# A two-layer transformer kernel: the set-up is put in another order, keys are projected ahead of queries, and the first stack load is split in three

## The chip, the cores and the metric

The kernel runs on one core of a Trainium2 chip, as one launch. The metric is the device time of the whole program in microseconds (us), less is better. A profiled execution also has a span, from its first to its last instruction.

The engines are TensorE (PE; its weight loads are PEld), VectorE (DVE), ScalarE (ACT), GpSimd (POOL) and SyncE (SP). Each runs its own list of instructions in order and waits on semaphores. SP's list holds nearly all DMAs; ACT issues a few.

## The reference

The input x is 8 sequences of 512 tokens with 256 channels. Two layers are computed, each an attention to a context of the same length and a feed-forward part:

```
x = x + attention_0(layernorm(x), context, mask)     # 16 heads of 16 channels
x = x + ffn_0(layernorm(x))                          # router keeps 4 of 16 blocks, relu
x = x + attention_1(layernorm(x), context)           # no mask
x = x + ffn_1(layernorm(x))                          # gelu

attention(q, c): softmax((q Wq + bq)(c Wk + bk)^T / 4) (c Wv + bv) Wo + bo
```

The mask is an integer array of 512 x 512, all ones in these inputs. A query row that the mask closes to all keys must get equal weights, so its scores are made zero: the kernel multiplies layer 0's queries by `rowany`, which is 1 where a row has any open key.

## The kernel before

**Runs, groups, steps.** A run is one sequence in one layer: `r` is 0 to 15, layer 0 for `r < 8`. Its 16 heads make four groups of four, `g` is 0 to 63. All engines walk through the same steps `t`, of 8 slots `s`; step `t` computes the scores of group `t`, the second scores and the exponentials of group `t-2`, and so on. What belongs to a run stands at fixed steps from `4r`: `STATS` -4 (statistics and normalising of x), `TURN` -3 (x turned on TensorE), `PROJ` -2 (projections of query and key), `VAL` 0 (value projection, halves in steps `4r` slot 2 and `4r+1` slot 6), `OUT` 8. For run 0 the steps before `t = 0` are the set-up.

**Projections and the stack.** A run's query and key are made in two pairs, `m = 0, 1`, of 8 heads. `project(r, m, kind)` has `kind` 0 for the query (weights `wq` times the turned x, `xnT`) and 1 for the key (`wk` times the context `cT`). It fills one PSUM bank; ACT copies it to `q32` with the bias (`projected`); GpSimd's `parts` splits it into an upper and a lower 16-bit half (`qhl`), for a query of layer 0 after the product with `rowany`. `q32` and `qhl` are used again by the next one. SP writes the halves to an image in DRAM, three DMAs each (`rows_out`), and when all six of a pair have landed reads the stack back from it (`rows_in`: two DMAs, 768 KB). The stack has 48 rows for each of two heads, and the scores are products of its query part and its key part. Before any score, GpSimd fills a row of the stack with a constant, and `v_sb` with ones.

In a step `PROJ + m`, slot 0 holds the query and slot 4 the key. The context `cT` has one buffer: SP's `load_c(r)` (line 337) in step `PROJ - 1` waits for run `r-1`'s last key projection and for its last value projection, in slot 6 of that same step. TensorE waits on `c_in` for it at the first key projection of a run.

**Set-up before the first score.** SP issues, in this order: x of run 0, the mask, `wq`, `wk`, the context, four small loads of biases, then the weights and biases needed later, and x of run 1. VectorE makes the statistics of x, then from the mask `keep`, `kept`, `rowany`, `maskT` (nine steps counted in `setup_v`). TensorE sums `keep` over keys for `rowany` (line 697) after the turns of x, and counts all kept entries with a one-column product (line 700). GpSimd makes small constants, normalises x, then the memsets of stack and `v_sb` (`constants_second`), then the bias `bo` added to x (`add_bias`); `spread` and `penT` (`constants_third`) come in step 1. The query's first `parts` waits for all nine mask steps.

**What sets the order.** Two loops write each engine's list; a turn table (`slot_turns`, `turn_tables`) counts the PSUM banks' fills and drains so that the waits are constants.

Of the kernel before, what the change touches and what calls it, by code (L numbers as in the profile page):

```python
# [34 lines left out]
def merged(nc, ins, out, B, S, D, FF):  # L35
# [67 lines left out]

    V_SLOTS, O_SLOTS = (2, 6), (6, 2)

# [31 lines left out]
    def slot_turns(t, s):  # L137
# [14 lines left out]
        for m in range(2):  # L152
            r = at_step(t, PROJ + m)
            if r is not None and s in (0, 4):
                yield ("p", r, m, s // 4), "act", 1
# [65 lines left out]
    with ExitStack() as ctx:  # L221
# [30 lines left out]
        half = sb("half", [P, TB], F32)  # L252
        q32 = sb("q32", [P, S], F32)
# [44 lines left out]
        wqk_in, wv_in, wo_in, bqk_in = sem("wqk_in"), sem("wv_in"), sem("wo_in"), sem("bqk_in")  # L298
# [6 lines left out]
        img_w, stk = sem("img_w"), [sem("stk0"), sem("stk1")]  # L305
# [3 lines left out]
        dld, recd, rsc, otd = sem("dld"), sem("recd"), sem("rsc"), sem("otd")  # L309
        setup_g, setup_v, setup_p = sem("setup_g"), sem("setup_v"), sem("setup_p")  # L310
# [4 lines left out]
        G_IDENT, G_ONES, G_ROWS, G_ALL, V_SETUP = 5, 7, 9, 13, 9  # L315
# [15 lines left out]
        def _(sp):  # L331
# [5 lines left out]
            def load_c(r):  # L337
                if r > 0:
                    sp.wait_ge(kfilled, KF["p", r - 1, 1, 1] + 1)
                    sp.wait_ge(qfilled, QF["v", r - 1, 1] + 1)  # L340
                b = r % B
                sp.dma_start(cT[:, :, :], ctxT[:, :, b * S:(b + 1) * S]).then_inc(c_in, 16)

            def load_wqk(l):
                if l > 0:
                    sp.wait_ge(kfilled, KF["p", B - 1, 1, 1] + 1)
                sp.dma_start(wq[:, :, :], ins["wq"][l].rearrange("(k p) c -> p k c", p=P)).then_inc(wqk_in, 16)
                sp.dma_start(wk[:, :, :], ins["wk"][l].rearrange("(k p) c -> p k c", p=P)).then_inc(wqk_in, 16)
# [37 lines left out]
            def rows_in(n):  # L386
# [31 lines left out]
            load_wqk(0)  # L418
            load_c(0)
            for l in range(2):  # L420
                sp.dma_start(bqk[:, l, 0:4:2], ins["bq"][l].rearrange("(m p) -> p m", p=P),
                             allow_slow_non_contiguous=True).then_inc(bqk_in, 16)
                sp.dma_start(bqk[:, l, 1:4:2], ins["bk"][l].rearrange("(m p) -> p m", p=P),
                             allow_slow_non_contiguous=True).then_inc(bqk_in, 16)
# [10 lines left out]
            for t in range(T_FIRST + 1, T_LAST + 1):  # L435
# [4 lines left out]
                for m in range(2):  # L440
                    r = at_step(t, PROJ + m + 1)
                    if r is not None:
                        rows_out(2 * r + m, 1)
# [10 lines left out]
                for m in range(2):  # L454
                    r = at_step(t, PROJ + m)
                    if r is not None:
                        rows_out(2 * r + m, 0)
# [10 lines left out]
                if t == TB * B + PROJ - 2:  # L468
                    load_wqk(1)
# [15 lines left out]
        def _(pe):  # L485
# [15 lines left out]
            def query_scores(g, qt, pair, masked):  # L501
                if qt == 0 and pair == 0 and g % 2 == 0:
# [143 lines left out]
            def step(t, masked):  # L646
                for s in range(8):
# [16 lines left out]
                    for m in range(2):  # L664
                        r = at_step(t, PROJ + m)
                        if r is not None and s in (0, 4):
                            project(r, m, s // 4)
# [24 lines left out]
            for t in range(T_FIRST, PROJ):  # L692
# [6 lines left out]
            pe.wait_ge(setup_v, 3)  # L699
            pe.matmul(ps_o[:, 0:1], onesf, kept[:, :], start=True, stop=True).then_inc(setup_p, 1)  # L700
            for t in range(PROJ, 0):
                step(t, False)
            pe.wait_ge(setup_v, V_SETUP)
            pe.wait_ge(setup_g, G_ROWS)
# [11 lines left out]
        def _(act):  # L716
# [27 lines left out]
            def projected(r, m, kind):  # L744
                u = 4 * r + 2 * m + kind
# [43 lines left out]

            act.wait_ge(bqk_in, 16 * 4)  # L790
            for t in range(T_FIRST, T_LAST + 1):
# [6 lines left out]
                for s in range(8):  # L798
# [5 lines left out]
                    for m in range(2):  # L804
                        r = at_step(u // 8, PROJ + m)
                        if r is not None and u % 8 in (0, 4):
                            projected(r, m, u % 8 // 4)
# [27 lines left out]
        def _(dve):  # L835
# [7 lines left out]
            def values(r, half_):  # L843
                dve.wait_ge(qfilled, QF["v", r, half_] + 1)
                if half_ == 0:
                    dve.wait_ge(bv_in, 16 * (layer_of(r) + 1))
                    dve.wait_ge(setup_g, G_ROWS)
# [121 lines left out]
        def _(pool):  # L969
# [13 lines left out]
            def constants_second():  # L983
                k_rows = stack[:, :, :].bitcast(F32).rearrange("p (a k t) c -> p a k (t c)", k=2, t=4)[:, :, 1, :]
                pool.memset(k_rows, MAX_SCALE_TWICE).then_inc(setup_g, 1)
                pool.memset(v_sb[:, :, :, :].rearrange("p a h w -> p (a h w)"), 1.0).then_inc(setup_g, 1)
                pool.wait_ge(setup_g, G_ROWS)

            def constants_third():
                pool.memset(spread[:, :], 1.0).then_inc(setup_g, 1)  # L990
                pool.memset(penT[:, :, :].rearrange("p a s -> p (a s)"), 0.0).then_inc(setup_g, 1)
                pool.wait_ge(setup_g, G_ONES + 4)
                width = FF // NB
                pool.affine_select(out=spread[:, :], in_=spread[:, :], compare_op=ALU.is_ge, fill=0.0,
                                   base=0, pattern=[[1, FF]], channel_multiplier=-width).then_inc(setup_g, 1)
# [172 lines left out]
```

## Time and profile before

| | us |
|---|---|
| median of 3 runs | 1390.28 (1389.57 to 1391.27) |
| the profiled execution | 1390.4 |
| its span | 1388.3 |
| PE busy | 1296.0 (93%) |
| DVE busy | 846.7 (61%) |
| ACT busy | 787.5 (57%) |
| POOL busy | 592.6 (43%) |
| first score (line 508) starts at | 38.45 |
| GpSimd's first `parts` (line 1053) starts at | 21.55 |

Busy times are unions of an engine's instructions; register, branch, semaphore and DMA-issuing instructions are not counted. The trace has all instructions of one execution with their start, and says for idle time of an engine which instruction or transfer ended it. A row of the timeline merges instructions of one kind that follow each other.

### The profile page before, as it was taken

What the parts mean: (1) busy time and instruction counts of PE and PEld (TensorE: products, weight loads), DVE (VectorE), ACT (ScalarE), POOL (GpSimd) and SP (SyncE); (2) the same over time, 40 slices, a digit from 0 to 9 for tenths busy, and PEclk for the clock granted to TensorE, in tenths of its full rate; (3) what the DMA queues carried; (4) which work ended last, traced back from release to release, by engine and by line L of the source; (5) the groups of instructions that cost most, each with busy time, mean ns of one, the idle gap of its engine ahead of it and who ended that gap; (6) DMA issues with size and microseconds to landing.
All of it is one profiled execution on the core that took longest, in us unless ns stands there. A gap on an engine that the chain in (4) does not pass through costs nothing. (4 is left out here: it accounts for less than half of the span.)

```text
span 1388.3 us, 22400 instructions
## 1 busy us (share of the span) xinstructions
PE 1296.0 (93%) x7670; PEld 625.3 (45%) x7670; DVE 846.7 (61%) x1601; ACT 787.5 (57%) x1490; POOL 592.6 (43%) x707
## 2 busy tenths in 40 slices
PE   3799999999999999999999999999999999999998
PEld 1322335444454544445444444323233233888887
DVE  3887866465565655655565565678778784344442
ACT  1277675555545555555555555576767778444443
POOL 6454453635436454454534543334433203543440
PEclk8699999999999999999999999999999999999999
DMA  5454542322413224232141321435435331000000
GB/s 153 95 130 134 136 121 62 88 48 84 101 55 89 44 74 102 64 89 50 63 100 47 90 59 53 100 105 146 125 89 123 107 83 56 26 30 16 31 16 31
DMA packets 107251, 111.62 MB, mean 80 GB/s; under 512 B 19840, under 2 KB 86144, under 8 KB 107136
## 3 DMA queue, kind: packets, MB, share of 16 engines
q1 hardware_dynamic: 95872, 93.11, 26.9%
q10 hardware_dynamic: 11264, 17.05, 3.6%
q8 instruction: 64, 1.05, 0.3%
q14 instruction: 51, 0.42, 0.1%
HBM read 63.21 MB, written 46.66 MB: 79 GB/s over the span
## 5 line engine op out<-in xcount | busy, mean ns | idle before, releaser
L841 DVE TENSOR_REDUCE nmax<-ps 128x1 bf16<-128x512 f32 x1024 | 652.7, 687 | 388.0 <-PE ps L508 386.4
L721 ACT ACTIVATE probs<-ps 128x512 f32<-128x512 f32 x1024 | 551.5, 597 | 430.6 <-PE ps L523 428.9
L537 PE MATMUL ps_o<-probs,v_sb 128*32 128x512 f32 x2048 | 272.9, 604 | 10.1 <-ACT oraw L754 6.4
L640 PE MATMUL ps<-w,hT 128*128 128x256 f32 x1536 | 244.7, 293 | 15.1 <-DVE x_sb L894 6.7
L640 PEld LDWEIGHTS ps<-w,hT 128*128 128x128 f32 x1536 | 201.3, 188 | 94.0 <-issue 71.7
L508 PE MATMUL ps<-stack 48*128 48x512 f16 x1024 | 216.6, 384 | 21.7 <-DMA stack<-img 16.4
L622 PE MATMUL ps<-xnTf,w 128*128 128x512 f32 x768 | 207.9, 406 | 4.5 <-ACT probs L721 3.4
L523 PE MATMUL ps<-stack 49*128 49x512 f16 x1024 | 203.5, 386 | 4.6 <-ACT probs L721 3.8
L523 PEld LDWEIGHTS ps<-stack 49*128 49x128 f16 x1024 | 49.8, 93 | 315.7 <-issue 168.4
L622 PEld LDWEIGHTS ps<-xnTf,w 128*128 128x128 f32 x768 | 134.7, 188 | 50.8 <-issue 17.7
L773 ACT ACTIVATE h<-ps,b 128x512 f32<-128x512 f32 x128 | 88.3, 690 | 97.3 <-PE ps L622 77.0
L886 DVE TENSOR_TENSOR hT<-h,hT 128x512 fp32r<-128x512 f32 x64 | 60.2, 940 | 127.2 <-ACT hT L778 127.2
L1080 POOL CAST hT<-h 128x512 fp32r<-128x512 f32 x64 | 39.0, 609 | 193.2 <-ACT h L773 193.2
L1056 POOL CAST qhl<-q 128x512 f16<-128x512 f32 x64 | 39.0, 610 | 153.9 <-ACT q L748 150.5
L1022 POOL TENSOR_SCALAR rstd<-mv 128x4 f32<-128x4 f32 x32 | 7.7, 242 | 188.5 <-DVE mv L876 188.5
L508 PEld LDWEIGHTS ps<-stack 48*128 48x128 f16 x1024 | 57.1, 95 | 62.2 <-DMA stack<-img 17.2
L1082 POOL TENSOR_TENSOR hT<-h,hT 128x512 fp32r<-128x512 f32 x64 | 81.3, 1270 | 5.2
L1065 POOL TENSOR_TENSOR oT<-num,rbc 128x512 f32<-128x512 f32 x32 | 40.9, 1278 | 94.3 <-DMA num<-oscr 94.3
L1058 POOL TENSOR_TENSOR qhl<-q,qhl 128x512 f16<-128x512 f32 x64 | 74.1, 1158 | 5.1
L1035 POOL TENSOR_SCALAR xn<-x_sb,rstd 128x256 f32<-128x256 f32 x128 | 73.7, 588 | 5.5 <-issue 5.3
L537 PEld LDWEIGHTS ps_o<-probs,v_sb 128*32 128x32 f32 x2048 | 41.1, 108 | 59.4 <-issue 24.1
L575 PE MATMUL ps<-wv,cT 128*128 128x256 f32 x256 | 66.5, 405 | 0.0
(81 smaller groups left out, 1074.5 us busy)
## 6 DMA issues: line engine op xcount, KB each, us to landing
img<-qhl SPq DMA_DIRECT2D x192, 128.0 KB
stack<-img SPq DMA_DIRECT2D x64, 384.0 KB, 5.9
oscr<-oraw ACTq DMA_DIRECT2D x64, 256.0 KB, 3.9
cT<-in_ctx SPq DMA_DIRECT2D x16, 512.0 KB, 3.7
rbc<-rscr SPq DMA_DIRECT2D x32, 256.0 KB
num<-oscr SPq DMA_DIRECT2D x32, 256.0 KB
x_sb<-in_x SPq DMA_DIRECT2D x8, 512.0 KB, 4.7
wraw<-in_L_ffn_w SPq DMA_DIRECT2D x32, 128.0 KB, 3.6
```

The lines of the kernel that those rows point to most:

```text
L508: last = pe.matmul(out_ap, stack[rows, q, qt * P:(qt + 1) * P], stack[rows, k, :], start=True, stop=not masked)
L523: last = pe.matmul(out_ap, stack[rows, k, kt * P:(kt + 1) * P], stack[rows, q, :], start=True, stop=not masked)
L537: last = pe.matmul(ps_o[32 * j:32 * (j + 1), :], v_sb[:, r % 2, kt * H + (g % TB) * G + j, :], probs[:, n % 3, j, :], start=(kt == 0), sto ...
L575: last = pe.matmul(bank[:, tt * D:(tt + 1) * D], cT[:, k, at], wv[:, k, :], start=(k == 0), stop=(k == KT - 1))
L622: last = pe.matmul(bank, w1[:, a, k, c * P:(c + 1) * P], xnTf[:, r % 2, b, k, :], start=(m == 0), stop=(r >= B and m == 5))
L640: last = pe.matmul(ps_y[:, tt // 2, tt % 2, :], hT[:, c % 2, a, tt * P:(tt + 1) * P], w2[:, b, c, :], start=(c == 0 and m == 0 and tt % 2 ...
L721: act.activation(probs[:, e % 3, j, :], ps[:, BANK["e", g, kt, j], :], ACT.Exp, scale=1.0 / DH**0.5).then_inc(kdrained, 1)
L773: act.activation(h32[:, :], ps[:, BANK["h", r, c], :], ACT.Relu if r < B else ACT.Gelu, bias=b1[:, layer_of(r), c:c + 1]).then_inc(kdraine ...
L841: dve.tensor_reduce(nmax[:, g % 2, c:c + 1], ps[:, BANK["s", g, qt, pair, a], :], AX_X, ALU.max).then_inc(qdrained, 1)
L1035: pool.tensor_scalar(xn[:, tt, :], x_sb[:, rows_of(r) + tt, :], rstd[:, 2, tt:tt + 1], rstd[:, 1, tt:tt + 1], ALU.add, ALU.mult).then_inc( ...
L1058: pool.tensor_tensor(qhl[:, kind, 1, :], q32[:, :], qhl[:, kind, 0, :], ALU.subtract).then_inc(qlo, 1)
L1082: pool.tensor_tensor(hT[:, c % 2, 1, :], h32[:, :], hT[:, c % 2, 0, :].bitcast(F32), ALU.subtract).then_inc(hlo, 1)
```

## The change

- SP keeps x, the mask and `wq` at its head; `wk`, the context of run 0 and the four bias loads go to the head of ACT's list, and ACT then runs a small exponential, `warm`, whose result nobody uses.
- Everywhere slot 0 of a projection step now holds the key and slot 4 the query (`project_at`). In the set-up the key of run 0's first pair stands alone, in step `STATS`, slot 4, ahead of the turns of x. `load_c` keeps its place and its waits. The waits for `wq` and `wk` are apart.
- TensorE's mask sums stand ahead of the turns of x, and the count behind the first query projection.
- `rows_out` writes the key first. The first pair's keys are read into the stack as soon as their three image DMAs have landed (`first_keys_in`, two DMAs); its queries follow in four, two for group 0 and two for group 1. Group 0 waits for its four DMAs (`stk_first`), group 1 for the rest.
- GpSimd's memset of the stack, of `spread` and `penT` and one affine select stand ahead of the normalising of x; the second affine select and the first half of `v_sb` behind the key's parts; the second half of `v_sb` and run 0's bias add in step 0.
- The first query's `parts` waits for `rowany` alone (`V_ROWANY`, 3 of the 9 mask steps).

```diff
+    def project_at(t, s):
+        if (t, s) == FIRST_KEYS:
+            return 0, 0, 1
+        for m in range(2):
+            r = at_step(t, PROJ + m)
+            if r is not None and s in (0, 4) and (r, m, s) != (0, 0, 0):
+                return r, m, 1 - s // 4
+        return None
+    FIRST_KEYS = (STATS, 4)
...
             def rows_out(n, kind):
                 m = n % 2
-                sp.wait_ge(qlo, 2 * n + kind + 1)
-                if kind == 0:
+                sp.wait_ge(qlo, 2 * n + 2 - kind)
+                if kind == 1:
                     need(sp, stk[(n + 1) % 2], 32 * ((n - 1) // 2 + 1), n)
...
+                if n == 0:
+                    for h0, arrived in ((0, stk_first), (2, stk[0])):
+                        for a in range(2):
+                            sp.dma_start(stack[64 * a:64 * a + QROWS, h0:h0 + 2, :],
+                                         img[0, 0].rearrange("(t a) r c -> a r t c", a=2)[a][:, h0:h0 + 2, :]).then_inc(arrived, 16)
+                    return
...
+            def first_keys_in():
+                sp.wait_ge(img_w, 48)
+                for a in range(2):
+                    sp.dma_start(stack[64 * a:64 * a + QROWS, 4:8, :],
+                                 img[0, 1].rearrange("(t a) r c -> a r t c", a=2)[a]).then_inc(stk_first, 16)
...
             def query_scores(g, qt, pair, masked):
-                if qt == 0 and pair == 0 and g % 2 == 0:
+                if qt == 0 and pair == 0 and g == 0:
+                    pe.wait_ge(stk_first, 64)
+                if qt == 0 and pair == 0 and (g == 1 or g % 2 == 0 and g > 0):
                     pe.wait_ge(stk[(g // 2) % 2], 32 * (g // 4 + 1))
...
             def project(r, m, kind):
                 if m == 0 and kind == 0:
-                    pe.wait_ge(wqk_in, 32 * (layer_of(r) + 1))
+                    pe.wait_ge(wq_in, 16 * (layer_of(r) + 1))
                     pe.wait_ge(kdrained, KD["x", r, 1] + 1)
                 if m == 0 and kind == 1:
+                    pe.wait_ge(wk_in, 16 * (layer_of(r) + 1))
                     pe.wait_ge(c_in, 16 * (r + 1))
...
-                    for m in range(2):
-                        r = at_step(t, PROJ + m)
-                        if r is not None and s in (0, 4):
-                            project(r, m, s // 4)
+                    if project_at(t, s) is not None:
+                        project(*project_at(t, s))
...
+            act.dma_start(wk[:, :, :], ins["wk"][0].rearrange("(k p) c -> p k c", p=P)).then_inc(wk_in, 16)
+            act.dma_start(cT[:, :, :], ctxT[:, :, 0:S]).then_inc(c_in, 16)
...
+            act.wait_ge(setup_g, 1)
+            act.activation(warm[:, :], half[:, :], ACT.Exp).then_inc(warmed, 1)
...
-                    if u == 0:
-                        pool.wait_ge(setup_v, V_SETUP)
+                    if n == 0:
+                        pool.wait_ge(setup_v, V_ROWANY)
                     pool.tensor_tensor(q32[:, :], q32[:, :], rowany[:, :], ALU.mult).then_inc(rowd, 1)
```

GpSimd's list in the set-up, first before. `rstd` and `xn` belong to the normalising of x, `q` and `qhl` to the parts, `bo_b` to the bias add.

```order
L980 MEMSET probs 128x128
L1022 TENSOR_SCALAR rstd<-mv 128x4 [waits mvd,setup_g]
L1024 TENSOR_SCALAR rstd<-mv 128x4
L1026 TENSOR_TENSOR rstd<-rstd,half 128x4 [waits var1]
L1035 TENSOR_SCALAR xn<-x_sb,rstd 128x256 [waits rsd,negd]
L1035 TENSOR_SCALAR xn<-x_sb,rstd 128x256 x3
L985 MEMSET stack 128x3x1024
L986 MEMSET v_sb 128x4096
L1045 TENSOR_TENSOR x_sb<-x_sb,bo_b 128x1024 [waits xnd,bo_in,setup_g]
L1053 TENSOR_TENSOR q<-q,rowany 128x512 [waits setup_v,kdrained]
L1056 CAST qhl<-q 128x512 [waits rowd]
L1058 TENSOR_TENSOR qhl<-q,qhl 128x512 [waits qhi]
```

And after:

```order
L1013 MEMSET probs 128x128
L1019 MEMSET stack 128x3x1024 [waits setup_g]
L1020 MEMSET spread 128x1024
L1021 MEMSET penT 128x1024
L1023 AFFINE_SELECT spread<-spread 128x1024 [waits setup_g]
L1057 TENSOR_SCALAR rstd<-mv 128x4 [waits mvd]
L1059 TENSOR_SCALAR rstd<-mv 128x4
L1061 TENSOR_TENSOR rstd<-rstd,half 128x4 [waits var1]
L1070 TENSOR_SCALAR xn<-x_sb,rstd 128x256 [waits rsd,negd]
L1070 TENSOR_SCALAR xn<-x_sb,rstd 128x256 x3
L1091 CAST qhl<-q 128x512 [waits kdrained]
L1093 TENSOR_TENSOR qhl<-q,qhl 128x512 [waits qhi]
```

The memsets of `stack`, `spread` and `penT` moved ahead of the first `rstd`, and the first parts behind `xn` are the key's, two rows without `rowany`; the memset of `v_sb` and the bias add no longer stand between `xn` and them.

TensorE's list around the first projection of run 1, in the copy of the loop without a mask, before. `wv,cT` is run 0's last value projection, `ps<-stack` are scores.

```order
L575 MATMUL ps<-wv,cT 128x256 [waits qdrained]
L575 MATMUL ps<-wv,cT 128x256 x3
L508 MATMUL ps<-stack 128x512 [waits qdrained]
L508 MATMUL ps<-stack 128x512 [waits kdrained]
L523 MATMUL ps<-stack 128x512 [waits qdrained,mdm0]
L523 MATMUL ps<-stack 128x512 [waits qdrained]
L508 MATMUL ps<-stack 128x512 [waits qdrained,stk1]
L508 MATMUL ps<-stack 128x512 [waits qdrained]
L564 MATMUL ps<-xnT,wq 128x512 [waits qdrained,kdrained,wqk_in]
L564 MATMUL ps<-xnT,wq 128x512
```

And after:

```order
L602 MATMUL ps<-wv,cT 128x256 [waits qdrained]
L602 MATMUL ps<-wv,cT 128x256 x3
L534 MATMUL ps<-stack 128x512 [waits qdrained]
L534 MATMUL ps<-stack 128x512 [waits kdrained]
L549 MATMUL ps<-stack 128x512 [waits qdrained,mdm0]
L549 MATMUL ps<-stack 128x512 [waits qdrained]
L534 MATMUL ps<-stack 128x512 [waits qdrained,stk1]
L534 MATMUL ps<-stack 128x512 [waits qdrained]
L591 MATMUL ps<-cT,wk 128x512 [waits qdrained,c_in,wk_in]
L591 MATMUL ps<-cT,wk 128x512
```

The same number of rows stands between the value projection and the first projection; the first one is now the key's, and the wait for the context (`c_in`) moved to it.

## Rows read from the trace of the kernel before

**Rows 1.** Busy time by stretch: us, then PE, PEld, DVE, ACT, POOL, clock, DMA.
```profile
200.00:875.00 675.00, 660.77 (x3851) 311.35 (x3843) 390.77 (x794) 369.67 (x710) 315.90 (x360) 1.00 0.29 74
```

**Rows 2.** Timeline of the set-up: start, us, engine, line, instruction, idle before and releaser.
```profile
2.03 0.20 POOL L980 MEMSET probs<- 128x128 f32 x1
...
4.79 1.41 DVE L869 BATCH_NORM_STATS2 stat<-x_sb 128x6 f32<-128x256 f32 x4 [4.79 <-DMA x_sb<-in_x]
...
6.80 0.24 POOL L1022 TENSOR_SCALAR rstd<-mv 128x4 f32<-128x4 f32 x1 [4.57 <-DVE mv L876]
...
7.65 1.23 DVE L919 TENSOR_SCALAR probs<-probs 128x2048 bf16<-128x2048 int32 x1 [1.04 <-DMA probs<-in_mask_1x1xSxS_if]
...
9.10 2.17 POOL L1035 TENSOR_SCALAR xn<-x_sb,rstd 128x256 f32<-128x256 f32 x4 [0.18 <-POOL rstd L1026]
...
10.34 2.10 PE L552 MATMUL ps<-ident_sb,xn 128*128 128x128 f32 x8 [10.34 <-POOL xn L1035]
...
11.21 2.66 POOL L985 MEMSET stack<- 128x3072 f32 x1
...
12.23 1.70 PE L697 MATMUL ps_o<-probs 128*128 128x512 bf16 x4
...
12.81 1.07 ACT L733 COPY xnT<-ps 128x512 f32<-128x512 f32 x2
...
14.96 1.96 PE L564 MATMUL ps<-xnT,wq 128*128 128x512 f32 x4
...
16.96 0.69 ACT L748 ACTIVATE q<-ps,bqk 128x512 f32<-128x512 f32 x1 [3.08 <-PE ps L564]
...
17.40 2.66 POOL L1045 TENSOR_TENSOR x_sb<-x_sb,bo_b 128x1024 f32<-128x1024 f32 x1
```

**Rows 3.** The same timeline, from the first parts to the first score.
```profile
21.55 1.15 POOL L1053 TENSOR_TENSOR q<-q,rowany 128x512 f32<-128x512 f32 x1 [1.50 <-DVE kept_all L929]
...
24.64 4.47 SPq L384 DMA_DIRECT2D img<-qhl  x6
...
26.15 1.15 POOL L1058 TENSOR_TENSOR qhl<-q,qhl 128x512 f16<-128x512 f32 x1
...
31.64 0.86 SPq L392 DMA_DIRECT2D stack<-img  x2
...
38.45 1.46 PE L508 MATMUL ps<-stack 48*128 48x512 f16 x6 [16.38 <-DMA stack<-img]
```

**Rows 4.** Timeline of GpSimd in steps 0 and 1.
```profile
47.98 0.24 POOL L1022 TENSOR_SCALAR rstd<-mv 128x4 f32<-128x4 f32 x1 [11.71 <-DVE mv L876]
...
53.75 1.04 POOL L994 TENSOR_SCALAR_AFFINE_SELECT spread<-spread 128x1024 bf16<-128x1024 bf16 x1
```

**Rows 5.** DMAs by line (KB, us to landing); context loads; instructions on the context (ns).
```profile
wraw<-in_L_ffn_w SPq DMA_DIRECT2D x32, 128.0 KB, 3.6
...
DMA to landing us min/median/max: 3.6/3.7/7.4
...
L575 PE MATMUL ps<-wv,cT x256: 379/379/796, 39.8 to 1133.8; 128*128 128x256 f32 x128
```

**Rows 6.** Timeline: context load and first projection of runs 1, 2 and 4.
```profile
60.76 0.37 SPq L342 DMA_DIRECT2D cT<-in_ctx  x1
...
62.09 1.96 PE L564 MATMUL ps<-xnT,wq 128*128 128x512 f32 x4 [0.31 <-DVE nmax L841]
...
111.56 0.38 SPq L342 DMA_DIRECT2D cT<-in_ctx  x1
...
114.08 1.96 PE L564 MATMUL ps<-xnT,wq 128*128 128x512 f32 x4 [0.53 <-ACT probs L721]
...
116.39 1.08 ACT L721 ACTIVATE probs<-ps 128x512 f32<-128x512 f32 x2 [1.94 <-PE ps L523]
...
238.82 0.40 SPq L342 DMA_DIRECT2D cT<-in_ctx  x1
...
242.13 1.88 PE L564 MATMUL ps<-xnT,wq 128*128 128x512 f32 x4
```

More of the change, by code:

```diff
@@ L417, in _ @@
             sp.dma_start(mraw, ins["maskT"].rearrange("(k p) q -> p k q", p=P)).then_inc(m_in, 16)
[L418 to L424, printed above, removed]
+            load_wq(0)
             load_bo(0)
@@ L456, in _ @@
                     if r is not None:
-                        rows_out(2 * r + m, 0)
+                        rows_out(2 * r + m, 1)
+                        if (r, m) == (0, 0):
+                            first_keys_in()
                 g = group_at(t, OE_LAG)
@@ L468, in _ @@
                 if t == TB * B + PROJ - 2:
-                    load_wqk(1)
+                    load_wq(1)
+                    load_wk()
                 if t == TB * (B - 1) + TURN + 1:
@@ L663, in step @@
                         turn("x", "a", r, s // 4)
-                    for m in range(2):
-                        r = at_step(t, PROJ + m)
-                        if r is not None and s in (0, 4):
-                            project(r, m, s // 4)
+                    if project_at(t, s) is not None:
+                        project(*project_at(t, s))
                     r = ffn_at(t, F_TURN, -1)
@@ L691, in _ @@
             pe.wait_ge(setup_g, G_IDENT)
-            for t in range(T_FIRST, PROJ):
+            for t in range(T_FIRST, TURN):
                 step(t, False)
@@ L698, in _ @@
             last.then_inc(setup_p, 1)
-            pe.wait_ge(setup_v, 3)
+            for t in range(TURN, PROJ + 1):
+                step(t, False)
+            pe.wait_ge(setup_v, V_ROWANY)
             pe.matmul(ps_o[:, 0:1], onesf, kept[:, :], start=True, stop=True).then_inc(setup_p, 1)
-            for t in range(PROJ, 0):
+            for t in range(PROJ + 1, 0):
                 step(t, False)
             pe.wait_ge(setup_v, V_SETUP)
-            pe.wait_ge(setup_g, G_ROWS)
             kept_count = pe.value_load(kept_all[0:1, 0:1], min_val=0, max_val=S * S)
@@ L788, in penalty_rows @@
                 act.copy(penT[0:NB, r % 2, :], ps[:, BANK["n", r], :].bitcast(BF16)[0:NB, 0:S]).then_inc(kdrained, 1)
+            act.dma_start(wk[:, :, :], ins["wk"][0].rearrange("(k p) c -> p k c", p=P)).then_inc(wk_in, 16)
+            act.dma_start(cT[:, :, :], ctxT[:, :, 0:S]).then_inc(c_in, 16)
+            for l in range(2):
+                act.dma_start(bqk[:, l, 0:4:2], ins["bq"][l].rearrange("(m p) -> p m", p=P),
+                              allow_slow_non_contiguous=True).then_inc(bqk_in, 16)
+                act.dma_start(bqk[:, l, 1:4:2], ins["bk"][l].rearrange("(m p) -> p m", p=P),
+                              allow_slow_non_contiguous=True).then_inc(bqk_in, 16)
+            act.wait_ge(setup_g, 1)
+            act.activation(warm[:, :], half[:, :], ACT.Exp).then_inc(warmed, 1)
             act.wait_ge(bqk_in, 16 * 4)
@@ L803, in _ @@
                     u = 8 * t + s - 1
[L804 to L807, printed above, removed]
+                    if project_at(u // 8, u % 8) is not None:
+                        projected(*project_at(u // 8, u % 8))
                     r = ffn_at(u // 8, F_TURN + 1, 0)
@@ L1085, in _ @@
             constants_first()
+            constants_second()
             for t in range(T_FIRST, T_LAST + 1):
@@ L1089, in _ @@
                         hidden_halves(*F_AT[8 * t + s - 1])
-                    for m in range(2):
-                        r = at_step(t, PROJ + m)
-                        if r is not None and s in (1, 5):
-                            parts(r, m, s // 4)
+                    u = 8 * t + s - 1
+                    if project_at(u // 8, u % 8) is not None:
+                        parts(*project_at(u // 8, u % 8))
                     r = at_step(t, STATS)
@@ L1096, in _ @@
                         normalise("a", r)
-                    if t == STATS and s == TB:
-                        constants_second()
-                    if t == 1 and s == TB:
+                    if t == TURN and s == 0:
                         constants_third()
+                        value_ones(0)
+                    if t == 0 and s == 0:
+                        value_ones(1)
+                        add_bias("a", 0)
                     r = at_step(t, TURN)
-                    if r is not None and s == TB:
+                    if r is not None and r > 0 and s == TB:
                         add_bias("a", r)
```

46 lines of the change are left out of this document (25 added, 21 removed).

## The prediction, as it was written before the changed kernel ran

> **What bounds the kernel now.** I read the busy time by stretch first. From 200 to 875 us TensorE is busy for 660.8 of 675 us [rows 1]: whatever makes it wait there makes the kernel longer. Then I read the timeline of the set-up: the first score starts at 38.45 us, and TensorE had stood idle for 16.4 us before it until the stack landed [rows 3]. What is saved there moves all that follows, since nothing later hangs on a clock of its own. Last I looked at what the change does again in each of the 16 runs, which is the order of the first two projections; there the timeline has, for each run, the issue of the context load and the first projection behind it [rows 6].
>
> **The set-up, step by step.** Times are from the start of the span.
>
> Loads. Before, all ride on SP's queue: x has landed at 4.8, the mask at 7.65, so the mask's 1,024 KB took 2.86 us behind x [rows 2], about 2.8 us per MB. Now the key weights and the context, 768 KB together (2.1 us at that rate), ride on ACT's queue beside them. x lands between 4.8 (they cost it nothing) and 6.9 (all of them go ahead); I take 6.2, two loaded queues treated alike (x's 512 KB with another 512 KB beside it). The context then lands at about 7.6, when 1.5 MB are through as with the mask before, and the mask 2.1 later, at 9.7.
>
> The Trainium skill (DMA: Bandwidth & Descriptors, section Queues, rings and completion order) speaks against the second queue: each DMA engine takes turns between the queues that have work for it. No row here shows two loaded queues at once; the rule gives the 9.0 us of gain below, whereas loads that don't disturb each other would give 10.6 (the statistics and the mask come earlier, the query's parts end at 20.0) and a forecast of 1392.9.
>
> GpSimd. It is free at 2.2 before [rows 2]. The stack's memset (2.66) now stands ahead of the tokens, as do two memsets of 1,024 columns, 0.9 each by the same rate, and an affine select of 1.04 [rows 2, 4]: free at 7.7. The statistics of x came 2.0 after its landing (4.79 to 6.80), so at 8.2, the later of the two. Normalising took from 6.80 to 11.27 [rows 2], 4.5: done at 12.7 instead of 11.3. The moved memsets thus cost nothing as long as x lands after 5.7.
>
> TensorE. The key projection starts at 7.6; it took 1.96 in the set-up before [rows 2]; a matmul of the value projection takes 379 ns at the upper clock level and 796 at most [rows 5], so I allow twice that for an engine that has just begun: done at 11.5. The mask is compared from 9.7 (1.23), its column sums (1.70) run to 13.2, the turns of x (2.10) to 15.3, the copy of their second half (0.5) to 15.8, the query projection (1.96) to 17.8, its copy on ACT (0.69) to 18.5 [rows 2].
>
> Parts. The query's parts waited before for the whole mask: they started at 21.55, behind the last mask operation, and were out at 24.64, 3.1 us; without the row mask's product (1.15) they take 1.9 [rows 3]. Now the key's parts run at 12.7 to 14.6, then the second affine select and half of the memset of v (2,048 columns, 1.8) to 17.4; the query's parts wait for 18.5 and end at 21.6. The rest of the mask needs the 7.6 us it had behind the sums (13.9 to 21.5 [rows 2, 3]), so it is done at 20.8, well ahead of the first score.
>
> Image and stack. The key's parts ended at 27.30 and the stack load was issued at 31.64 [rows 3]: 4.3 for the image. The stack load took 6.8 to the first score (768 KB). Now the keys' half of the stack is on its way from 18.9, so at worst there at 25.7; behind the query's image (21.6 + 4.3 = 25.9) the first score waits for 192 KB only. A quarter of the bytes costs between 1.7 (a quarter of 6.8) and 6.8; the nearest row is the feed-forward weights' 128 KB with 3.6 [rows 5], which I take. First score at 29.5: **9.0 us earlier**, of them 3.0 because the query's parts end at 21.6 and not at 24.6, 2.7 because the key's parts no longer follow them, 3.2 from the smaller load. With all bounds on their good sides it is about 12, with the bad ones about 5.
>
> The same page of the Trainium skill (section Anatomy of one DMA) fits a DMA as about 2.0 us plus its bytes at 436 GB/s, on another issue path. That puts the 192 KB at 2.4 us, the forecast at 1393.3; but it also gives 3.8 us for the 768 KB that took 6.8 here, so the row decides.
>
> What the new cover must hide. The second pair's parts come at 25.9 (image free) to about 31.6; the other half of v's memset (1.8) and the bias add (2.66) follow, to 36.1. The next user, run 1's normalising, began 9.5 us after the first score [rows 3, 4], so now at 39.0: hidden, with 2.9 us to spare. ACT's issues and its early table load fall into time in which it waits for TensorE anyway. Groups 0 and 1 then go on as before, limited by the row maxima.
>
> **The other 15 runs.** Before, a run's query projection came first, and the key projection four slots later. Now the key projection is first, and it reads the context. The load of run r's context still waits for the last value projection of run r-1, and TensorE comes to the first projection soon after. The load takes 3.6 to 3.7 us after the first one [rows 5]. Run 1: issued at 60.76, landed at about 64.5, while the projection started at 62.09 [rows 6]: it will wait 2.4. Run 2: issued at 111.56, projection at 114.08, 2.52 apart: a wait of 1.2; runs 3 and 12 to 15 have the same shape, so 6 x 1.2 = 7.1. Run 4: 238.82 and 242.13, 3.31 apart: 0.4; runs 5 to 11 are alike, 8 x 0.4 = 3.1. Sum 12.6. Behind a wait the projection takes 1.96 and not 1.88 [rows 6], 0.08 more in the 8 runs that had none: 0.6. So **13.2 us of new waits**.
>
> Do they add up in full? Queued behind the waiting projection are the next scores, and ACT and VectorE live on them: after run 2's projection ACT had already waited 1.94 us for TensorE [rows 6], so there is no stock of filled banks to live from, and in runs 4 to 11 TensorE has 2% of idle time in all. I take all of it; the other end is half, 6.6. The second parts of a pair are now the query's, 1.15 longer in the first 8 runs, so the stack lands that much later; in the whole trace before, TensorE waits for a stack once, at the start, so I add nothing, with up to 1 us for runs 1 and 2, where steps are short.
>
> **The sum.** -9.0 + 13.2 = +4.2 us. The profiled execution took 1390.4 (span 1388.3), the median of the runs is 0.1 lower: 1394.5 us.
>
> **Rivals.**
> - Even: the gain is at its upper end (x undisturbed, clock level up early, load near 1.7): -12 + 13.2 = +1.2, 1391.5; or a third of the waits is taken up elsewhere, 1390.1. For it: the split load and the two queues have no row of their own. 0.22.
> - Faster: the waits at the first projection are taken up. Place: the slots behind it, where TensorE itself waited, 0.53 before run 2's projection and later for ACT's drains. If those waits shrink by what the new ones cost, only the gain is left: 1381.5. From 7.0 us on (53% of the new waits hidden) the kernel is faster by more than 0.2%. Against it: ACT runs dry there. 0.09.
> - Much slower: the set-up gains only 5 or less, since the first stack load, with the keys' load and the other half around it on the same engines, takes as long as the whole did: +8.2, 1398.6. For it: 6.8 us is the only row of a stack load in the set-up. 0.11.
> - The forecast's own case, +2.8 to +7.5: 0.58.
>
> **How the numbers follow.** A measurement of this kernel can tell about 0.2%, 2.8 us, from no change. Slower than 1393.1: the forecast's case and the much slower one, 0.69. Within: 0.22. Faster than 1387.5: 0.09. The forecast's own range is 1393.1 to 1398; for 8 in 10 I go down to 1388.8, through the even case and a wait that is half hidden, and up to 1398.5.
>
> **What would show it.** In the new trace the first score should start near 29.5 (26 to 33), with TensorE idle before it until the stack; the key projection of runs 1 to 15 should be preceded by a wait for the context, 2.4, 1.2 and 0.4 us by shape, 13 in all, and the query projections by none. The value projections should stand about 9 us ahead of before in run 0, 4 ahead after run 3, level after run 11 and 4 behind at the end. I am wrong if no wait for the context shows, if these waits show and the lead at run 15 is still there, or if the first score starts after 34 or before 26.

## The result, and the profile after

The changed kernel takes 1402.31 us (1400.91 to 1404.94, four runs), the kernel before beside it 1390.42; the ratio is 1.0088 [1.007, 1.0105]. It is slower, as forecast, but by 11.9 us and not by 4.1, and outside the range that was given.

| | before | after |
|---|---|---|
| the profiled execution, us | 1390.4 | 1400.9 |
| its span | 1388.3 | 1398.8 |
| PE busy | 1296.0 | 1303.0 |
| first score starts at | 38.45 | 30.76 |
| last value projection ends at | 1134.18 | 1144.65 |

The timeline of the set-up (start, us, engine, line, instruction, idle time before it and what ended that) answers to [rows 2, 3]:

```profile
5.62 1.41 DVE L902 BATCH_NORM_STATS2 stat<-x_sb 128x6 f32<-128x256 f32 x4 [5.62 <-DMA x_sb<-in_x]
...
9.21 3.75 PE L591 MATMUL ps<-cT,wk 128*128 128x512 f32 x4 [9.21 <-DMA cT<-in_ctx]
...
9.57 3.12 POOL L1070 TENSOR_SCALAR xn<-x_sb,rstd 128x256 f32<-128x256 f32 x4 [0.19 <-POOL rstd L1061]
...
12.75 1.91 PE L722 MATMUL ps_o<-probs 128*128 128x512 bf16 x4
...
14.71 0.69 ACT L774 ACTIVATE q<-ps,bqk 128x512 f32<-128x512 f32 x1 [8.66 <-DMA bqk<-in_L_xattn_wk_b]
...
15.46 1.00 POOL L1091 CAST qhl<-q 128x512 f16<-128x512 f32 x1 [2.76 <-ACT q L774]
...
16.52 1.96 PE L591 MATMUL ps<-xnT,wq 128*128 128x512 f32 x4 [0.82 <-ACT xnT L759]
...
18.52 0.69 ACT L774 ACTIVATE q<-ps,bqk 128x512 f32<-128x512 f32 x1 [2.14 <-PE ps L591]
...
18.89 1.80 POOL L1033 MEMSET v_sb<- 128x2048 f32 x1
...
20.66 1.15 POOL L1088 TENSOR_TENSOR q<-q,rowany 128x512 f32<-128x512 f32 x1
...
22.56 1.15 POOL L1093 TENSOR_TENSOR qhl<-q,qhl 128x512 f16<-128x512 f32 x1
...
23.74 1.80 SPq L398 DMA_DIRECT2D img<-qhl  x3
...
28.02 1.74 SPq L409 DMA_DIRECT2D stack<-img  x4
...
30.76 1.46 PE L534 MATMUL ps<-stack 48*128 48x512 f16 x6 [8.63 <-ACT q L774]
```

The first score stands 7.69 us earlier. Two rows are to be seen. ACT's copy of the first keys (14.71) waits for a bias load, 1.75 us after the projection that it reads has ended (9.21 + 3.75). And GpSimd has no gap from 15.46 to the query's product: the keys' parts, the affine select and the memset of `v_sb` end at 20.69, while the query has been copied since 19.21. So the late bias moves the query's parts. (The last row names the ACT copy as releaser; the two loads that group 0's queries wait for landed at 30.11 and 30.72.)

The key projections of runs 1, 2, 3, 5, 12 and 14 in the same view, for [rows 6]:

```profile
56.38 3.38 PE L591 MATMUL ps<-cT,wk 128*128 128x512 f32 x4 [3.07 <-DMA cT<-in_ctx]
...
111.13 1.96 PE L591 MATMUL ps<-cT,wk 128*128 128x512 f32 x4 [1.88 <-DMA cT<-in_ctx]
...
168.38 3.65 PE L591 MATMUL ps<-cT,wk 128*128 128x512 f32 x4 [1.88 <-DMA cT<-in_ctx]
...
329.31 1.96 PE L591 MATMUL ps<-cT,wk 128*128 128x512 f32 x4 [0.23 <-issue]
...
920.45 1.96 PE L591 MATMUL ps<-cT,wk 128*128 128x512 f32 x4 [1.68 <-DVE nmax L874]
...
1034.63 2.94 PE L591 MATMUL ps<-cT,wk 128*128 128x512 f32 x4 [1.72 <-DMA cT<-in_ctx]
```

Every key projection waits for its context now; where the row names another releaser, the context still landed within 0.1 us ahead of the start (920.36 for the row at 920.45). Over runs 1 to 15 these waits sum to 15.9 us; the query projections that stood there before had 3.5, so 12.4 are new. Three of the six take 3.38, 3.65 and 2.94 us instead of 1.96. The busy time by stretch (us, then PE, PEld, DVE, ACT, POOL, granted clock, DMA share, GB/s) shows why; the last row answers to [rows 1]:

```profile
168.40:171.80 3.40, 3.40 (x4) 1.04 (x4) 0.29 (x5) 0.00 (x0) 2.76 (x6) 0.51 0.15 52
1035.40:1038.80 3.40, 3.40 (x12) 0.72 (x14) 0.22 (x1) 0.65 (x2) 0.00 (x0) 0.51 0.00 0
...
200.00:875.00 675.00, 658.40 (x3828) 310.46 (x3821) 391.74 (x792) 367.45 (x706) 315.44 (x359) 1.00 0.28 73
```

Behind the waits of runs 3 and 14 TensorE works at the lower of its two clock levels for 3.4 us. A third such stretch lies at 55.84, in run 1's wait and behind it. The kernel before has none between 61.4 us, where the last one from its set-up ends, and its last microseconds. From 200 to 875 us the clock is full, and TensorE is busy for 2.4 us less than before, which is what the short waits there sum to.

The lead of after over before, at the end of each run's last value projection, says where the time went:

| run | 0 | 1 | 2 | 3 | 11 | 13 | 14 | 15 |
|---|---|---|---|---|---|---|---|---|
| lead, us | 8.1 | 4.3 | 2.95 | -0.1 | -4.4 | -6.75 | -9.4 | -10.5 |

Run 2 loses 1.35, just its new wait (1.88 less 0.53). Runs 3 and 14, with a stretch at the lower level, lose 3.05 and 2.68 for new waits of 1.35 and 1.19. Runs 4 to 11 lose 4.3 together for waits that sum to 2.35.

### The profile page after: what moved, and what is told of

It is laid out like the page before. It is cut to its first block and busy times, and to the rows that moved or that the text cites. A ratio compares the mean times of both kernels' runs of the same rounds, so it can differ in the third digit from the quotient of the medians.

```text
span 1398.8 us, 22405 instructions
## 1 busy us (share of the span) xinstructions
PE 1303.0 (93%) x7670; PEld 627.1 (45%) x7670; DVE 847.6 (61%) x1601; ACT 787.7 (56%) x1491; POOL 593.3 (42%) x708
## 3 DMA queue, kind: packets, MB, share of 16 engines
q8 instruction: 64, 1.05, 0.3%
## 5 line engine op out<-in xcount | busy, mean ns | idle before, releaser
L591 PE MATMUL ps<-cT,wk 128*128 128x512 f32 x128 | 68.9, 664 | 25.1 <-DMA cT<-in_ctx 19.5
```

The costliest lines, as they stand in the source:

```text
L591: last = pe.matmul(bank, (wq, wk)[kind][:, k, m * P:(m + 1) * P], xnT[:, k, :] if kind == 0 else cT[:, k, :], start=(k == 0), stop=(k == K ...
```

## The experiments

**Which part costs what.** First the two parts of the change alone. `q_first` keeps the changed set-up and gives back the old order in runs 1 to 15 (the places that count the turns follow):

```diff
             if r is not None and s in (0, 4) and (r, m, s) != (0, 0, 0):
-                return r, m, 1 - s // 4
+                return r, m, 1 - s // 4 if r in (0,) else s // 4
```

> The changed kernel, but runs 1 to 15 project the query first and the key second, as before; run 0 and the set-up stay changed. Theory (context wait): all of the loss comes from TensorE's waits for the context at the first key projection of runs 1 to 15 and from clock falls behind them; the set-up's lead of 7.7 us at the first score then stays to the end: 1390.4 - 7.7 = 1382.7, within 1.5. Rival (set-up): the new set-up itself costs something in the steps behind it, by DMA traffic or a disturbed clock: the lead shrinks after run 0 and the time is 1386 or more.

Measured: 1382.84 us (1382.64 to 1385.89), ratio 0.9952 [0.9938, 0.9966]. No key projection of runs 1 to 15 waits, the first score stands at 30.19, and there is no stretch at the lower level after the set-up's. The set-up's gain reaches the end nearly whole: 8.3 us at the first score, 7.7 between the medians.

`before_keys` is the other half, the kernel before with keys first in runs 1 to 15:

```diff
-                yield ("p", r, m, s // 4), "act", 1
+                yield ("p", r, m, s // 4 if r == 0 else 1 - s // 4), "act", 1
...
-                            project(r, m, s // 4)
+                            project(r, m, s // 4 if r == 0 else 1 - s // 4)
```

> The kernel before with one part of the change alone: runs 1 to 15 project the key first; the set-up is the old one. Context wait: 15 waits that sum to about 13.7 us plus up to three stretches of 3.4 us at the lower clock level, about 1.5 us each: 1404 to 1409, and the trace shows the waits and the query projections without any. Rival (set-up): under 1396, since the loss would belong to the set-up.

Measured: 1409.61 us, ratio 1.0135 [1.0119, 1.015]: 19 us for the order alone, as much as lies between `q_first` and the change (19.5). So the two parts add up, and the order's price is 19, not 13.

**Which runs cost it.** In `keys_4_11` keys are first in runs 0 and 4 to 11 only, in `keys_long` in runs 0 to 3 and 12 to 15 (the same line, with these runs in the list).

> The changed kernel with the key first in runs 0 and 4 to 11 only, where the wait for the context is 0.2 to 0.4 us; the query first in the others. Context wait: 8 short waits with what hangs on them, 4.3 us in the changed kernel's trace: 1382.7 + 4.3 = 1387.0, and no fall of the clock in the middle, so little scatter. Rival (order): the key's place costs by itself, through parts and stack, in every run alike: 8/15 of 18.2, 1392.4.

> The changed kernel with the key first in runs 0, 1 to 3 and 12 to 15 only, where the wait for the context is 1.6 to 3.1 us. Context wait with clock falls: waits 9.3 us and falls behind some of them, 14.3 us in the changed kernel's trace: 1397, with a scatter of some us that goes with the granted clock. Context wait without the clock mattering: 1392. Rival (order): 7/15 of 18.2, 1391.2.

Measured: 1386.99 us (1385.81 to 1388.27), 4.15 above `q_first`, and 1398.09 us (1394.93 to 1399.25), 15.25 above it; together 19.4, the whole price. In `keys_4_11` the eight waits sum to 2.3 us, so 1.8 us come beside them, some 0.23 for each wait, and there is no stretch at the lower level behind the set-up. In `keys_long` one of 10.24 us stands at run 1, and stretches of 3.41 us stand behind the waits of runs 2 (1.96) and 12 (1.67); its runs go with the mean granted clock, from 1394.93 us at 0.989 to 1398.45 and 1399.25 at 0.984 and 0.985.

**Does a wait cause the fall of the clock?** Stretches of 3.4 us also appear without a wait for the context, so the ones behind such waits could be chance. Two stand near the end (in `q_bqk2` below at 1153.5, in `mid_late` at 1161.7), behind an idle gap of 1.24 us that all sixteen kernels have there. Four stand at run 1, between 57.8 and 60.8 us (in `mid_2us`, `q_vsetup`, `q_bqk` and `q_bqk2` below), though TensorE idles for 0.44 us at most at a time there: of the twelve kernels with the query first in run 1, four have this stretch, and of the four with the key first (the change, `before_keys`, `keys_long`, `halves`) all have one; `before_keys` has another at 71.1, past its wait. In `mid_2us` it costs run 1 1.4 us of its lead with no wait for the context. So what run 1 of the change lost beyond its wait may not be the wait's.

Three kernels put waits of other lengths where `keys_4_11` has short ones and no fall: SyncE holds the load of runs 4 to 11 to a later point of the step (in `mid_late` until TensorE has filled the step's last scores for ACT, in `mid_2us` until VectorE has read its own last ones, in `mid_3us` until the first scores of the next step stand).

```diff
                 sp.wait_ge(qfilled, QF["v", r - 1, 1] + 1)
+                if 4 <= r < 12:
+                    sp.wait_ge(kfilled, KF["e", TB * r - 5, TB - 1, G - 1] + 1)     # mid_late
+                    sp.wait_ge(qdrained, QD["s", TB * r - 3, TB - 1, 1, 1] + 1)     # mid_2us, in its place
+                    sp.wait_ge(kfilled, KF["e", TB * r - 4, 0, 1] + 1)              # mid_3us, in its place
```

> The change with keys ahead of queries in runs 0 and 4 to 11 only (1386.99 us as measured, with waits of 0.15 to 0.45 us ahead of eight key projections and no fall of the granted clock behind any), and SyncE now holds the context's load of runs 4 to 11 back to the point of its step at which the loads of the first and last runs land, so that each of the eight key projections should wait about 2.7 us. By the waits alone: eight times 2.7 beside 0.3, with the same lost overlap, gives 1387.0 + 8 x 2.4 = 1406. By the theory that a wait of this length is followed by a stretch at the lower clock level which costs 1.5 us each time: 8 x 1.5 more, 1418. Between the two: falls behind some of the waits, each 1.5 us. If no fall stands behind any of eight waits of that length, the falls of the change aren't caused by its waits.

Measured: 1390.2 us (1389.02 to 1392.04). The waits came out at 0.70 us (run 4's at 0.96), not at 2.7, so this run says nothing of long waits. 3.5 us more of waiting stand beside the 3.2 that it lost. No fall stands behind any of the eight. The two that follow set the waits right.

> The change with keys ahead of queries in runs 0 and 4 to 11 only, and the context's load of runs 4 to 11 held back further: until VectorE has read the last scores of the step, which should let each of the eight key projections wait about 1.8 to 2.1 us, as in runs 2, 3 and 12 to 15 of the change. By the waits alone, from the form with waits of 0.70 us (1390.2): 8 x (1.95 - 0.70) more, 1400. By the theory that such a wait is often followed by a stretch at the lower clock level at 1.5 us each: falls behind some of the eight, 1.5 us each, up to 1412. If none of the eight has a fall behind it, the falls of the change aren't due to its waits and the 4 us that the waits don't account for are still open.

> The same with the load of runs 4 to 11 held until TensorE has filled the first two banks of the next step's scores: eight waits of about 2.9 us. By the waits alone: 1390.2 + 8 x (2.9 - 0.70) = 1408. With a stretch at the lower level behind each: 8 x 1.5 more, 1420. If falls come from waits, there should be more of them here than with the waits of 2 us.

Measured: 1405.1 us (1404.86 to 1406.42) with eight waits of 2.03 to 2.33, and 1428.37 us (1426.83 to 1430.91) with eight of 2.88 to 3.6. In `mid_2us` one wait of the eight has a fall, in `mid_3us` every one, and five of those eight stretches last 6.83 us. First the key projection of run 5 in `mid_3us` in the timeline:

```profile
328.35 3.75 PE L594 MATMUL ps<-cT,wk 128*128 128x512 f32 x4 [3.09 <-issue]
```

The busy time by stretch behind it, and in the last row behind the wait of run 6:

```profile
328.35:331.70 3.35, 3.35 (x4) 1.13 (x4) 0.00 (x0) 0.00 (x0) 1.94 (x4) 0.50 0.18 65
331.80:333.90 2.10, 2.10 (x8) 0.85 (x7) 0.80 (x2) 1.23 (x3) 0.00 (x0) 0.50 0.00 0
333.94:340.00 6.06, 5.50 (x37) 2.12 (x36) 3.03 (x5) 4.22 (x9) 2.31 (x3) 1.00 0.19 57
420.16:424.30 4.14, 4.14 (x8) 1.27 (x8) 0.00 (x0) 0.00 (x0) 1.98 (x4) 0.50 0.16 55
```

Run 5 of `mid_2us` in the timeline, where no fall follows:

```profile
325.80 1.96 PE L594 MATMUL ps<-cT,wk 128*128 128x512 f32 x4 [2.22 <-issue]
```

The stretch behind it, and the one behind the wait of run 8, the only one of the eight with a fall:

```profile
325.80:329.20 3.40, 3.39 (x16) 1.37 (x20) 0.87 (x2) 1.09 (x3) 2.65 (x5) 1.00 0.17 58
590.90:594.20 3.30, 3.00 (x4) 1.17 (x4) 0.00 (x0) 0.00 (x0) 2.99 (x5) 0.50 0.14 48
```

At the full level the four matmuls of the projection take 1.96 us and TensorE begins 12 more within 3.4 us of the wait; at the lower level the four take 3.75 us and fill that time alone. In `mid_2us` run 8 takes 1.5 us longer than its neighbours (90.0 against 88.5 from one key projection to the next). Between the two spans lie 22.0 us (1424.8 and 1402.8), of which 8 x 0.95 = 7.6 are the longer waits; the other 14.4 go with 37.6 us more at the lower level, 0.38 us for each. At that price the 44.4 us behind the eight waits of `mid_3us` cost 17 us. So a wait of 3 us is followed by the fall each time here, and the fall costs about 2.1 us beside the wait's 3.1.

Counting the waits at key projections by their length: about 3 us, eight falls of eight in `mid_3us` (and one each at run 1 of the change, 3.07, of `keys_long`, 2.93, and of `before_keys`, 2.82); 2.0 to 2.3 us, one of eight in `mid_2us`, and one at the one of `halves` below; 1.6 to 2.0 us, two of six in the change, in `before_keys` and in `keys_long` each; under 1 us, none of the eight in `mid_late`. Those at run 1 weigh less, as said. Whether one given wait of 2 us draws the fall isn't foretold by its length.

**Is it the load's landing?** `halves` leaves the keys first and loads the context in two halves of columns, the first one as soon as the first value projection has read it:

```diff
+                for half_ in range(2):
+                    sp.wait_ge(qfilled, QF["v", r - 1, half_] + 1)
+                    cols = slice(half_ * S // 2, (half_ + 1) * S // 2)
+                    sp.dma_start(cT[:, :, cols], ctxT[:, :, b * S + cols.start:b * S + cols.stop]).then_inc(c_in, 16)
```

> The changed kernel, key first in all runs, but the context of runs 1 to 15 is loaded in two halves of 256 tokens: the first as soon as the first value projection of the run before is done, the second, 256 KB, behind the second one as now. Context wait: 256 KB land some 2.9 us after the issue (the wq of layer 1 did) and not 3.7, so waits of about 1.6 for run 1, 0.4 for the six other long ones, none for runs 4 to 11, 4 us in all, and no clock falls behind them: 1382.8 + 4.6 = 1387.4. If the clock falls came from something other than the long waits, they stay, and it is 1392 or more.

Measured: 1387.05 us (1385.37 to 1389.06), ratio 0.9977 [0.9968, 0.9987]. The waits fall to 2.06, 0.86, 0.77, eight of nothing and 0.65 to 0.73, and behind those under 1 us there is no fall. So the wait is the load's, and 15 of the 19 us come back without touching the order.

**What the set-up's parts are worth**, each by undoing it in `q_first`. `q_unsplit` loads the first stack as before, in two DMAs behind the whole image:

> The kernel with the query first in runs 1 to 15 and the new set-up, but the first pair's stack load in two DMAs of 384 KB behind the whole image, as before. Theory (the load's size): the first score comes 6.8 us after the query's image (28.0) and not 2.7: 4.1 us later, 1386.9. Rival: the load is a fixed cost whatever its size: 1383.

```profile
27.41 0.86 SPq L407 DMA_DIRECT2D stack<-img  x2
...
34.34 0.13 PEld L518 LDWEIGHTS ps<-stack 48*128 48x128 f16 x4 [12.62 <-DMA stack<-img]
```

Measured: 1386.43 us (1385.23 to 1387.8), first score at 34.34. The whole load takes 6.93 us from its issue to the first score, as before ([rows 3], 6.81); the split one took 2.74 in the change.

`q_memset` puts the three memsets, and the affine select that follows them, behind the normalising of x:

> The query-first form (1382.84 us) with one part of the change undone: the three memsets of the row stacks stand behind the normalising of x on GpSimd again, where they stood before the change. If the memsets lie on the path to the first score: GpSimd's parts wait for them, some 2.4 us later, first score near 32.6 and 1385.2. If GpSimd has that time to spare there (the parts wait for the mask sums or ScalarE's copies anyway): first score within 0.4 of 30.2 and 1382.8.

```profile
12.60 2.65 POOL L1020 MEMSET stack<- 128x3072 f32 x1
...
15.20 0.69 ACT L775 ACTIVATE q<-ps,bqk 128x512 f32<-128x512 f32 x1 [9.06 <-DMA bqk<-in_L_xattn_wk_b]
...
18.43 0.78 POOL L1092 CAST qhl<-q 128x512 f16<-128x512 f32 x1
```

Measured: 1385.76 us (1384.48 to 1387.1), first score at 33.47, 3.3 later. The keys are copied at 15.89, but GpSimd comes to their parts at 18.43: so these four do lie on the path.

`q_vsetup` lets the query's parts wait for the whole mask again (`V_SETUP` for `V_ROWANY`):

> The kernel with the query first in runs 1 to 15 and the new set-up, but the first query's parts wait for all nine mask steps again. In the changed kernel's trace the last mask step ends at 19.6 and the query's product starts at 20.66, behind GpSimd's memset, so the shorter wait is worth nothing: 1382.8, no change. Rival (the prediction's 3.0 us from there): 1385 or more.

Measured: 1383.64 us (1381.92 to 1384.34), first score at 30.46: no change. The mask is done at 19.6 in the change, and GpSimd comes to the query only at 20.66.

**The late bias.** `q_bqk` issues layer 0's bias loads ahead of `wk` and the context and lets ACT wait for these two only; `q_bqk2` does the latter alone:

```diff
-            act.wait_ge(bqk_in, 16 * 4)
+            act.wait_ge(bqk_in[0], 32)
```

> The kernel with the query first in runs 1 to 15 and the new set-up, but ACT's queue starts with layer 0's two bias loads, then the key weights and the context, then layer 1's biases, and ACT waits for layer 0's alone. Theory: the key's copy waited for the last bias load (14.69), which put GpSimd's whole chain off; now it starts when the key projection is done, about 13.4, and the query's parts are bound by the query's own copy: first score about 1 us earlier, 1381.8. Rival: the bias loads hide behind the turns of x: 1382.8 or, by the later context, 1383.3.

> The query-first form of the change (queries ahead of keys in runs 1 to 15, keys ahead in run 0 alone; 1382.84 us), and ScalarE's first copy of the keys waits for the first layer's two bias loads only, with all four loads issued in the same order as in the change (after the context). Theory (the copy of the keys stands still for the last of four small loads: 14.71 in the change, the first two had landed at 10.23 and 12.17): the copy starts when the key projection ends, near 13.0 to 13.3, the parts behind it come about 1.4 us earlier, the first score near 28.8 where the query-first form has 30.19, and the time is 1381.4. Rival (something else ends last there, the mask sums, the queries or the query's parts, which come from x): first score within 0.4 of 30.2 and 1382.8.

Measured: `q_bqk` 1385.48 us (1384.62 to 1386.58), 2.6 above `q_first`, and `q_bqk2` 1382.81 us (1381.38 to 1384.74), no different from it. In `q_bqk` the context comes later:

```profile
12.79 3.74 PE L592 MATMUL ps<-cT,wk 128*128 128x512 f32 x4 [12.79 <-DMA cT<-in_ctx]
```

Two loads of 1 KB ahead of it held the context back by 3.7 us (12.65 against 8.99 in `q_first`). In `q_bqk2` the copy starts when the projection ends and the query's parts are out at 22.11, 1.05 earlier than in `q_first`, but the first score stands where it stood:

```profile
13.25 0.69 ACT L775 ACTIVATE q<-ps,bqk 128x512 f32<-128x512 f32 x1 [7.13 <-PE ps L592]
...
21.40 1.67 SPq L420 DMA_DIRECT2D stack<-img  x2
23.11 1.80 SPq L399 DMA_DIRECT2D img<-qhl  x3
27.49 1.74 SPq L410 DMA_DIRECT2D stack<-img  x4
```

SP waits for the keys' image until 21.4, issues the keys' stack load, and only at 23.11 the query's image. `q_keyload` puts that load behind the image:

```diff
                         rows_out(2 * r + m, 0 if r in (0,) else 1)
+                        if (r, m) == (0, 0):
+                            first_keys_in()
```

> The query-first form with ScalarE waiting for the first layer's biases only (1382.81 us; there the query's parts ended 1.05 us earlier, at 22.11, yet the first score stood at 30.16, since SyncE was held at the keys' stack load, whose image landed at 21.4, and issued the query's image at 23.11). Now the keys' stack load stands behind the query's image on SyncE's list. Theory: the query's image is issued at 22.2 and the first score stands near 29.2; 1381.8. Rival: the keys' load (384 KB), issued 2 us later, now lands last or the image takes as much longer: first score at 30 or later, 1382.8 or more.

Measured: 1381.83 us (1381.47 to 1384.28), ratio 0.9939 [0.9926, 0.9953], the best kernel here, 8.7 us ahead of before. The first score stands at 29.63. That is 0.5 us earlier and not 1.0: the query's parts were out 0.5 later in this execution (the image's issue follows them at 22.62), and SP adds nothing to them any more. At the end 1.0 us lies between the medians of this kernel and `q_bqk2`, too little to be told from none.

## Why the prediction was wrong

Read from the lead run by run, the sum in the profiled executions is -8.1 (the lead in run 0) + 12.4 (new waits) + 1.95 (beside the eight short waits) + 4.25 (beside the waits of runs 1, 3 and 14, where the clock falls) = +10.5, as measured. The prediction had -9.0 + 12.6 + 0.6.

- **The step that failed: "13.2 us of new waits" as the whole price of a wait.** "Do they add up in full?" was asked downward only, with half as the other end. A wait costs its length and, in some cases, TensorE's clock. From the lead: run 1 lost 1.1, run 3 1.7 and run 14 1.5 beyond their waits, 4.3 in all; three stretches of 3.41 us at 0.38 a us would be 3.9. `mid_3us` shows that a wait does it; of run 1's 1.1 that isn't shown, since four kernels have that stretch without the wait. The median lies 1.4 us above the profiled execution, which was the quickest of four and had the highest mean clock (0.987 against 0.985 and 0.986); that these hold more falls is likely, and only the one trace shows them.
- **The restart** ("0.08 more in the 8 runs that had none") is 0.24 us each: runs 4 to 11 lost 4.3 for 2.35 of waits, and `keys_4_11` 4.15 for 2.3. The timeline shows where it goes, here at run 5, before the change and after it:

```profile
327.69 0.62 PE L640 MATMUL ps<-w,hT 128*128 128x256 f32 x3
328.15 1.88 PE L564 MATMUL ps<-xnT,wq 128*128 128x512 f32 x4
...
328.45 0.62 PE L667 MATMUL ps<-w,hT 128*128 128x256 f32 x3
```

Before, the projection starts 0.46 us after the row ahead of it, 0.16 before that row ends. After (its row at 329.31 stands above), it starts 0.86 us after that row's start, so it lost 0.40 where the row counts 0.23 as idle. The difference is the overlap that is gone, and with the longer projection (1.96 for 1.88) it makes the 0.24.

- **The waits themselves** were forecast well: 2.4, 1.2 and 0.4 for 2.8, 1.05 to 1.35 and 0.23 to 0.40, the sum 12.6 for 12.4. They came from the distance between two rows and a landing time [rows 5, 6].
- **The set-up's gain**, 9.0, was 7.7, by two misses of opposite sign. The query's parts end at 23.71 and not at 21.6: 0.9 gained for 3.0. Two inputs were late. The context landed at 9.07, not 7.6, and the copy of the keys waited for the last of four bias loads, which the prediction did not follow onto ACT's queue. Against that, the load of 192 KB took 2.74 us and not 3.6: 4.1 gained for 3.2. The third term, 2.7 for the keys' parts, held. The fit from the Trainium skill (DMA: Bandwidth & Descriptors, section Anatomy of one DMA), set aside there for a row of another transfer, gave 2.4 and was nearer.
- **The taken order of loads** came out at 5.62 for x (6.2 said, 4.79 with no second queue beside it) and 9.75 for the mask (9.7). The memsets ahead of the tokens cost 0.4 us at most (statistics out at 7.44, the next step at 7.82) and hid the rest, and `q_memset` shows what they spared: 3.3.
- **The rivals.** Both "even" and "faster" fell with the waits, which were taken up nowhere. ("Faster" comes to 1381.3 by its own terms, not to 1381.5.) "Much slower" was nearest in time, by a cause that was not there: the set-up's gain stayed above 7.
- **What would show it:** the first score in the window named, all waits in place, but the lead at 8.1, -0.1, -4.4 and -10.5 where 9, 4, 0 and -4 were given. The set-up's miss is 0.9 of that; the others are the falls and the overlap.

## What to carry to other kernels

Ask of two operations that change places which of them needs the later input: the order that saves time once, in the set-up, costs it in each of the repeats, and a run-0 exception (`q_first`) keeps the gain without the price. Price a new wait of the busiest engine from both sides: its length and the overlap that it breaks are the lower end, and where the granted clock can fall behind it, half as much again or more must be in the range. And when loads move to another queue, follow every small one of them to the instruction that waits for it.

## What the runs showed of the hardware

- Behind idle gaps of about 3 us TensorE went to its 1.2 GHz level in all eight cases of `mid_3us` and stayed there for 3.4 or 6.8 us; behind gaps of 1.6 to 2.3 us in 8 of 27; behind 0.7 to 1.0 us in none of eight. It also fell now and then with shorter gaps alone: behind one of 1.24 us in two of 16 traces, and at run 1 in four of 12 with none over 0.44. A stretch of 3.4 us cost 1.1 to 1.7 us.
- The two 1 KB bias loads ahead of the context held it back for 3.7 us, as long as a 512 KB load takes from issue to landing once the kernel runs (3.6 to 3.7 median). They write single 4-byte values. The Trainium skill (DMA: Bandwidth & Descriptors, section Rules for kernel authors) says that a transfer whose last dimension isn't contiguous becomes one descriptor per element; 3.7 us for 2 KB agree with a cost that goes by the pieces and not by the bytes. The pieces alone are not the price, though: in the kernel before, with all loads on SP's queue, the four bias loads landed within 1.5 us of the context (10.49 to 11.99), and in the change, with SP's queue loaded beside theirs, within 5.6 (9.07 to 14.69). What the second queue has to do with it was not varied.
- Four stack loads of 96 KB landed 2.1 to 2.3 us from their own issue, two of 384 KB 4.5 and 6.4 us (before): a quarter of the bytes took between a third and half of the time.
